# LoRA steps reordered, and the slot marks moved to GpSimd, in a fused MoE and LoRA kernel

**Profile.** The page is one execution under the profiler, slowest core; times in us unless marked ns, Lnnn a source line. Parts: engine busy times, 40 slices in busy tenths (PEclk is TensorE's granted clock), DMA queues, the critical chain, the costliest instruction groups (busy, mean ns, idle before and its releaser), DMA issues.

```text
span 279.5 us, 5205 instructions
## 1 busy us (share of the span) xinstructions
PE 259.4 (93%) x1217; PEld 213.3 (76%) x1217; DVE 231.9 (83%) x397; ACT 181.4 (65%) x331; POOL 147.2 (53%) x465
## 2 busy tenths in 40 slices
PE   7898999999999999999999999999997788767985
PEld 7667888988888888988888888888885566555862
DVE  4996879999999989899999999998786675576682
ACT  5953868777777777877767777775643452535542
POOL 0592762849495866707664444660079972660000
PEclk9997999999999999999999999999998997999999
DMA  6752033333323433332333312300000101100012
GB/s 201 272 174 90 4 114 113 115 113 114 113 113 128 143 143 141 122 117 113 114 113 113 106 34 85 113 1 0 2 1 0 39 0 40 39 38 38 0 40 75
DMA packets 7042, 23.96 MB, mean 86 GB/s; under 512 B 1136, under 2 KB 1648, under 8 KB 7024
## 3 DMA queue, kind: packets, MB, share of 16 engines
q1 hardware_dynamic: 6880, 23.50, 23.9%
q10 hardware_dynamic: 144, 0.26, 0.3%
HBM read 21.66 MB, written 2.10 MB: 85 GB/s over the span
## 4 chain that ended last, share of the span: by engine, by line
PE 84%; DVE 10%; ACT 3%; issue 2%; DVEq 0%; ACTq 0%
PE G L332 8%; PE G L333 8%; PE D L332 8%; PE G L334 8%; PE U L332 8%; PE U L333 8%; PE U L334 8%; PE D L333 8%; PE D L334 8%; DVE a_lo L791 2%; PE OB L442 2%; DVE g L803 2%; DVE z_lo L839 2%; PE OB L334 1%; PE HB L332 1%
## 5 line engine op out<-in xcount | busy, mean ns | idle before, releaser
L556 ACT ACTIVATE g<-G 128x512 f32<-128x512 f32 x110 | 65.9, 599 | 60.6 <-PE G L334 44.3
L978 POOL CAST xg<-x_hl 128x64 fp32r x256 | 70.7, 329 | 32.8 <-issue 32.8
L803 DVE TENSOR_TENSOR g<-g,U 128x512 f32<-128x512 f32 x98 | 67.2, 685 | 21.5 <-PE U L334 16.7
L791 DVE TENSOR_TENSOR a_lo<-g,a_hi 128x512 fp32r<-128x512 f32 x98 | 69.7, 712 | 0.1
L543 ACT ACTIVATE a_hi<-g 128x512 fp32r<-128x512 f32 x98 | 61.1, 623 | 0.7 <-DVE g L803 0.7
L1028 POOL TENSOR_TENSOR w_raw<-y 128x32 f32 x128 | 34.6, 309 | 28.8 <-DVE y L817 17.0
L785 DVE TENSOR_TENSOR w_lo<-w_raw,w_hi 128x512 fp32r<-128x512 f32 x62 | 43.9, 708 | 0.0
L537 ACT ACTIVATE w_hi<-w_raw 128x512 fp32r<-128x512 f32 x69 | 43.0, 623 | 0.0
L332 PE MATMUL D<-a_hi,w_hi 128*128 128x512 f32 (+1 forms) x92 | 33.4, 363 | 0.0
L333 PE MATMUL D<-a_lo,w_hi 128*128 128x512 f32 (+1 forms) x92 | 32.9, 358 | 0.0
L334 PE MATMUL D<-a_hi,w_lo 128*128 128x512 f32 (+1 forms) x92 | 32.8, 357 | 0.0
(11 more groups left out here) (169 smaller groups left out, 502.6 us busy)
## 6 DMA issues: line engine op xcount, KB each, us to landing
w_raw<-skill_w SPq DMA_DIRECT2D x23, 768.0 KB, 4.2
acc<-xT SPq DMA_DIRECT2D x8, 256.0 KB, 5.7
out_dram<-w_raw SPq DMA_DIRECT2D x8, 256.0 KB, 2.0
w_raw<-shared_w SPq DMA_DIRECT2D x2, 256.0 KB, 4.9
w_raw<-shared_w ACTq DMA_DIRECT2D x1, 256.0 KB, 2.9
cond_er<-condT SPq DMA_DIRECT2D x16, 4.0 KB
const_sb<-const SPq DMA_DIRECT2D x1, 216.0 KB, 5.9
const_sb<-const SPq DMA_DIRECT2D x1, 195.5 KB, 4.6
```

Of the source, the lines that this page charges most:

```text
L556: act.activation(g[(ring + j) % NB][:], G[j % 2][:], ACT.Gelu_apprx_tanh).then_inc(gelu_done, 1)
L791: dve.tensor_tensor(a_lo[a][:], U[q % 2][:] if early else g[a][:], a_hi[a][:].bitcast(f32), ALU.subtract).then_inc(alo_done, 1)
L803: dve.tensor_tensor(U[j % 2][:] if early else g[a][:], g[a][:], U[j % 2][:], ALU.mult).then_inc(mul_done, 1)
L978: last = pool.tensor_copy(x[:, :, i * S:(i + 1) * S], x_hl[:, :, ds(row[i], S)])
```

**Starting point.**

| what | value |
|---|---|
| time, median of 3 runs | 280.23 us (279.9 to 281.33) |
| the profiled execution: time, span | 281.28 us, 279.5 us |
| PE busy | 259.4 us (93%) |
| DVE busy | 231.9 us (83%) |
| ACT busy | 181.4 us (65%) |
| POOL busy | 147.2 us (53%) |
| chain that ended last | PE 84%, DVE 10%, ACT 3%, issue 2% |

**Computes.**

```python
# layer 0: for each expert, and for the shared one with weight 1
g = einsum('bsh,hi->bsi', x, gate_w); u = einsum('bsh,hi->bsi', x, up_w)
out += we[:, None, None] * einsum('bsi,ih->bsh', gelu(g) * u, down_w)
x = x + out
# layer 1
out = jnp.einsum('btc,oc->bto', x, W_base) + b_base
h = jnp.einsum('btc,erc->bter', x, As)
lora = jnp.einsum('bter,eor,be->bto', h, Bs, w)
x = x + out + lora * SCALING
```

**Change tried.** In the list of each engine the LoRA steps are placed anew. z of tile t is split in the step before its in products; the out product comes one step after the in products; the output of tile t is written in the step of its out product. In products may start before the former output is written, as the wait for OB stands behind the HB product. The first in products come in step 2 of unit 27 (before in step 1), the last woven ones in step 0 of unit 30. VectorE's sum of a pair lies between the weighing and the split of h. Apart from that, `mark_slots` goes from VectorE to GpSimd, between its split of x tile 4 and that of tile 5.

```diff
--- before.py
+++ after.py
@@ -57,6 +57,7 @@
 WC = GU + NB * H
 NC = 3
 WARM = 10
+MARK = 5
 CH = WC // NC
 
 
@@ -214,7 +215,7 @@
         o_done, out_ready = sem("o_done"), sem("out_ready")
         stored = [sem(f"stored{i}") for i in range(OUTS)]
         dve_step = sem("dve_step")
-        warm_ready = sem("warm_ready")
+        warm_ready, pos_ready = sem("warm_ready"), sem("pos_ready")
 
         block = ctx.enter_context(nc.Block())
 
@@ -427,9 +428,10 @@
                 pe.wait_ge(zlo_done, t + 1)
                 if t > 0:
                     pe.wait_ge(hlo_done, t)
-                    pe.wait_ge(out_ready, t)
                 z = (z_hi[t % 2][:], z_lo[t % 2][:])
                 product(HB[:], lora[0], z, True, True).then_inc(h_done, 1)
+                if t > 0:
+                    pe.wait_ge(out_ready, t)
                 product(OB[:], lora[1], z, True, False)
 
             def lora_out_product(t):
@@ -485,11 +487,13 @@
 
             unit(26, 1, "s", "f", 2, t=3)
             pe.wait_ge(lora_split, 1)
-            for v, t in ((27, 0), (28, 2), (29, 4)):
-                steps = [(0, lora_out_product, (t - 1,))] if t > 0 else []
-                unit(v, (v + 1) % 2, "s", "s", 2, t=v - 23, after_step=steps + [
-                    (1, lora_in_products, (t,)), (2, lora_out_product, (t,)), (3, lora_in_products, (t + 1,))])
-            unit(30, 1, "s", "s", 2, t=7, after_step=[(0, lora_out_product, (5,))])
+            unit(27, 0, "s", "s", 2, t=4, after_step=[(2, lora_in_products, (0,)), (3, lora_out_product, (0,))])
+            for v in (28, 29):
+                t = 2 * (v - 28) + 1
+                unit(v, (v + 1) % 2, "s", "s", 2, t=v - 23, after_step=[
+                    (0, lora_in_products, (t,)), (1, lora_out_product, (t,)),
+                    (2, lora_in_products, (t + 1,)), (3, lora_out_product, (t + 1,))])
+            unit(30, 1, "s", "s", 2, t=7, after_step=[(0, lora_in_products, (5,)), (1, lora_out_product, (5,))])
             down(30, 1, "s", 2, 2, (sh_hi, sh_lo))
             down(30, 1, "s", 2, 3, (sh_hi, sh_lo))
 
@@ -619,12 +623,12 @@
 
             unit(26, 1, between=[(0, split_lora, ())])
             act.wait_ge(bias_in, 16)
-            for v, t in ((27, 0), (28, 2), (29, 4)):
-                steps = [(1, output, (t - 1, OB))] if t > 0 else []
-                unit(v, (v + 1) % 2, between=steps + [
-                    (1, split_z, (t,)), (1, split_h, (t,)), (3, output, (t, OB)),
-                    (3, split_z, (t + 1,)), (3, split_h, (t + 1,))])
-            unit(30, 1, between=[(1, output, (5, OB)), (2, split_z, (6,))])
+            unit(27, 0, between=[(1, split_z, (0,)), (2, split_h, (0,)), (3, split_z, (1,)), (3, output, (0, OB))])
+            for v in (28, 29):
+                t = 2 * (v - 28) + 1
+                unit(v, (v + 1) % 2, between=[(0, split_h, (t,)), (1, split_z, (t + 1,)), (1, output, (t, OB)),
+                                              (2, split_h, (t + 1,)), (3, split_z, (t + 2,)), (3, output, (t + 1, OB))])
+            unit(30, 1, between=[(0, split_h, (5,)), (1, output, (5, OB)), (2, split_z, (6,))])
             high_part(first_step(30, "s") + NB - 1, 1)
             split_h(6)
             output(6, OB)
@@ -761,15 +765,7 @@
                 seen(step(dve.tensor_tensor(place, at_full, moved[:], ALU.add)))
                 seen(step(dve.tensor_tensor(
                     place_k[:], hot[:], place.unsqueeze(1).to_broadcast([P, K, E]), ALU.mult)))
-                step(dve.reduce_sum(pos[:], place_k[:], AX.X))
-
-            def mark_slots():
-
-                dve.wait_ge(const_rest_in, 16)
-                seen(count[0])
-                for k in range(K):
-                    dve.tensor_scalar(at_slot[:, k, :], const_sb[:, C_IOTA:C_ID], pos[:, k:k + 1], None, ALU.is_equal)
-                dve.tensor_copy(pos_rep[:], pos[:].unsqueeze(2).to_broadcast([P, K, P])).then_inc(slots_ready, 1)
+                dve.reduce_sum(pos[:], place_k[:], AX.X).then_inc(pos_ready, 1)
 
             count_units()
 
@@ -868,7 +864,7 @@
 
             unit(0, 1, ring=0, between=[(0, keep_halves, ()), (0, number_fulls, ()), (1, compare_units, ()),
                                          (2, name_experts, ()), (3, place_rows, ())])
-            unit(1, 0, ring=0, between=[(0, mark_slots, ()), (2, finish_shared, (0, 1, 0))])
+            unit(1, 0, ring=0, between=[(2, finish_shared, (0, 1, 0))])
             weighed = [0]
 
             def slot_weights_copied():
@@ -912,18 +908,18 @@
             unit(26, 1, between=[(1, finish_routed, (25, 0, "f")), (2, split_lora, ())])
             seen(scaled)
 
-            def lora_steps(j, t):
-
-                return [(j, split_z, (t,)), (j, weigh_h, (t, HB, HB[:])), (j, split_h, (t,))]
-
-            unit(27, 0, between=[(0, add_pairs, (0,)), (1, finish_shared, (26, 1, 3))] + lora_steps(1, 0)
-                 + [(2, add_pairs, (1,))] + lora_steps(3, 1))
-            unit(28, 1, between=[(0, add_pairs, (2,)), (1, finish_shared, (27, 0, 4))] + lora_steps(1, 2)
-                 + [(2, add_pairs, (3, 27))] + lora_steps(3, 3))
-            unit(29, 0, between=[(0, add_pairs, (4, 28)), (1, finish_shared, (28, 1, 5))] + lora_steps(1, 4)
-                 + [(2, add_pairs, (5, 29))] + lora_steps(3, 5))
-            unit(30, 1, between=[(0, add_pairs, (6,)), (1, finish_shared, (29, 0, 6, 7)), (2, add_pairs, (7,)),
-                                 (2, split_z, (6,))])
+            def scaled_h(j, t, finished=0):
+
+                return [(j, weigh_h, (t, HB, HB[:])), (j, add_pairs, (t + 1, finished)), (j, split_h, (t,))]
+
+            unit(27, 0, between=[(0, add_pairs, (0,)), (1, finish_shared, (26, 1, 3)), (1, split_z, (0,))]
+                 + scaled_h(2, 0) + [(3, split_z, (1,))])
+            unit(28, 1, between=scaled_h(0, 1) + [(1, finish_shared, (27, 0, 4)), (1, split_z, (2,))]
+                 + scaled_h(2, 2, 27) + [(3, split_z, (3,))])
+            unit(29, 0, between=scaled_h(0, 3, 28) + [(1, finish_shared, (28, 1, 5)), (1, split_z, (4,))]
+                 + scaled_h(2, 4, 29) + [(3, split_z, (5,))])
+            unit(30, 1, between=scaled_h(0, 5) + [(1, finish_shared, (29, 0, 6, 7)), (2, split_z, (6,)),
+                                                   (2, add_pairs, (7,))])
             low_part(first_step(30, "s") + NB - 1, 1)
             finish_shared(30, 1, 7, 8)
             weigh_h(6, HB, HB[:])
@@ -948,16 +944,30 @@
             pool.wait_ge(weights_ready, 1)
             w_all = wn[:, 2, :].unsqueeze(2).to_broadcast([P, K, P])
             pool.tensor_copy(w_rep[:, 0], w_all).then_inc(w_rep_done, 1)
-            pool.wait_ge(const_rest_in, 16)
-            pool.tensor_copy(ident[:], const_sb[:, C_ID:C_END])
             pool.wait_ge(w_rep_done, 1)
             pool.tensor_tensor(w_rep[:, 1], w_all, w_rep[:, 0].bitcast(f32), ALU.subtract).then_inc(rep_ready, 1)
 
-            for t in range(1, TILES):
+            def split_x(t):
+
                 pool.wait_ge(x_hi_done, t + 1)
                 c = slice(t * N, (t + 1) * N)
                 pool.tensor_tensor(x_hl[:, 1, c], acc[:, c], x_hl[:, 0, c].bitcast(f32), ALU.subtract
                                    ).then_inc(x_lo_done, 1)
+
+            def mark_slots():
+
+                pool.wait_ge(const_rest_in, 16)
+                pool.tensor_copy(ident[:], const_sb[:, C_ID:C_END])
+                pool.wait_ge(pos_ready, 1)
+                for k in range(K):
+                    pool.tensor_scalar(at_slot[:, k, :], const_sb[:, C_IOTA:C_ID], pos[:, k:k + 1], None, ALU.is_equal)
+                pool.tensor_copy(pos_rep[:], pos[:].unsqueeze(2).to_broadcast([P, K, P])).then_inc(slots_ready, 1)
+
+            for t in range(1, MARK):
+                split_x(t)
+            mark_slots()
+            for t in range(MARK, TILES):
+                split_x(t)
 
             pool.wait_ge(tables_ready, 1)
             pool.wait_ge(x0_lo_done, 1)
```

**Estimate beforehand.** TensorE was taken to bound the kernel nearly everywhere, never waiting between 40 and 204 us. 280.2 - 14 (tail) - 2 (first part) = 264.2 us, stated as 263.8; range 261 to 268 us.

**Outcome.** The edit saved 6.4% of the run time.

The changed kernel takes 262.14 us (median of 4 runs, 261.97 to 262.54), the kernel before, timed beside it, 280.06 us: a ratio of 0.936, 95% interval 0.933 to 0.938, or 17.9 us less. The profiled executions have spans of 279.5 and 260.2 us, 19.3 us apart; that is more than 17.9 because the profiled execution of the kernel before (281.28 us) had its clock low in three stretches of 3.4 us, a mean clock of 0.981, while in later executions of that kernel on one chip a mean of 0.987 or 0.988, which fits two such stretches, went with 279.5 to 280.1 us.

What follows compares the result with a forecast made beforehand.

Steps and rivals of the forecast that it cites:

- the 0.4 us taken off: Whole kernel: the terms summed to 264.2 us, and the prediction then said 263.8 us.
- the waits for z_lo would go, and the low clock behind them: Tail, six LoRA steps: splitting z a step earlier removes the waits and the clock dips, 14 us of 15 taken off.
- The waits, counted at 11.4 us: Tail: in products wait for the z_lo VectorE makes in the same step, six waits, 11.4 us in all.
- The low clock, counted at 3.6 us: Tail, 204 to 256 us: granted clock 0.93; if spent at half speed, 7% of 52 us, or 3.6 us.
- the way from h to the out product: Tail: 3.05 us from HB's start to h_lo's end, covered by fifteen products, 3.5 us, with 0.4 us to spare.
- the term of 2 us: First part: marking moved to GpSimd removes TensorE's 1.87 us wait; 2 us counted, with part of the clock dip.
- the marks ready at 21 to 21.7: First part: GpSimd marks from about 18.7, taking 2 to 3 us; TensorE would want the slots at 20.9.

**Why the prediction was right, and which term was too small.**

The forecast was 263.8 us, range 261 to 268, against 262.14 measured. Its own sum was 264.2; the 0.4 us taken off were given no reason.

The main cause of the 17.9 us: TensorE no longer stands ahead of the LoRA in products. In the trace before, it waited six times for z_lo, VectorE's low part of the LoRA input z, 11.4 us in total, because ScalarE and VectorE split z in the very step whose end the in products follow. Now z is split a step ahead, and from one in product to the next it takes 6.23 us where it took 8.2 to 9.8. With the new LoRA order alone the kernel took 266.03 us, 13.4 us less; with z split late again in the changed kernel it took 271.67 us, 9.5 us more. The clock has a share in the 17.9 us. Between executions whose mean granted clock was 1.0 (one of the kernel before, 276.68 us; two of the changed one, 261.97 and 262.03) the difference is 14.7 us, and the other 3.2 are stretches at the half clock that the kernel before has in most executions.

Step by step:

- That the waits for z_lo would go, and the low clock behind them: right. 11.4 us of waits and a granted clock of 0.93 became no wait and 1.00. The forecast took off 14 us here; the order alone gave 13.4 (11.1 to 15.5 by the interval of its ratio). The parts of these 14 us were not as forecast, and that they nearly cancel is luck. The waits, counted at 11.4 us, gave 12.8 in executions at a mean clock of 1.0 (276.68 against 263.88 us), as each wait costs TensorE some 0.27 us more than the idle time shown (a wait of 2.13 us made the way from one HB product to the next 8.64 us instead of 6.23). The low clock, counted at 3.6 us, was read from an execution of 281.28 us with two low stretches in the tail; each costs about 1.6 us, and the kernel's median of 280 us goes with one stretch fewer.
- That the way from h to the out product (weighing and split of h) would be covered by fifteen matmuls, with 3.05 us against 3.5: right, but nothing new. The forecast took the out product's place one step behind the in products for a part of the change; it lay there before too (HB at 222.97, out product at 226.56, 3.59 us). In the changed kernel the way took 2.95 us, and the out product started 3.46 us after HB, without a wait.
- The outputs and the wait for OB were not priced on their own in the forecast. With both put back a step late in the changed kernel, TensorE waited five times for the output and each distance was 6.97 us, 3.6 us in all; the time was 266.13 us, 4.0 more (the profiled executions lie 4.8 apart, of which 0.8 had been lost ahead of the edited steps). In the kernel before, the early z alone brought only 7.0 us, as one wait took the place of the other. What the new place of the pair sums gives was not measured alone.
- The marking of the slots, moved from VectorE to GpSimd: the mechanism was right, the term of 2 us was too small. The marking alone gave 3.3 us (1.0 to 5.1 by the interval of its ratio), and the gate product behind the table products came 3.1 us earlier in the trace. At a mean clock of 1.0 it gave 1.9 us (276.68 against 274.75, one execution each), so the wait was sized right, and what was too small was the part of the clock. The forecast had GpSimd's splits start at 13.5 us and the marks ready at 21 to 21.7. In fact they started at 11.47, as the wait for the constants that stood in front of them (2.34 us) moved behind four of them together with the marking; the marks were ready at 20.18 and TensorE lost nothing. The forecast read the splits' old start from the timeline and missed that the diff moves that wait. With the stretch at the half clock from 23.4 to 26.8 us gone too, the whole 1.87 us wait and some 1.2 us behind it were saved. With this term at 3.1 us the sum is 263.1 us.

The Trainium skill, "GPSIMD Engine Reference", section 4.1, says that an elementwise operation with two inputs takes GpSimd about twice as long as VectorE, and that one with a single input runs at roughly line rate. The traces agree on two inputs: a split of 512 columns took GpSimd 1.27 us (three in 3.80) against 0.69 on VectorE. For a single input they are no clean test: the marks of 312 columns took GpSimd 1.08 and 1.07 us, and VectorE 0.51 and 1.41. The whole marking took GpSimd 2.47 us and VectorE 3.11, and VectorE's last two operations, 1.41 and 1.34 us, each ended about 0.16 us behind one of GpSimd's splits. So a good part of what the marking cost VectorE was, by the trace, time in which GpSimd was splitting x; no run had VectorE mark while GpSimd was idle.

**What to carry to other kernels.**

When one engine's list waits at the same place in every round, look at which engines produce the operand in the same step, and move that work one step ahead in their lists; then check what frees the buffers, for the next wait in line may take over: here the output that empties OB took half of what was gained. Put the operation that empties a bank into the step of the product that fills it. To put each wait directly ahead of the one product that needs it costs nothing; that it gained anything here was not shown. When work goes to another engine, read its list anew from the first wait that moves with it: what stood behind that wait starts earlier.

**What the runs showed of the hardware.**

TensorE's granted clock fell to half, 1.2 of 2.4 GHz, at some waits and not at others as long. With the marking alone it fell at the end of the first wait, of 2.08 us (the matmuls behind it are 0.43 us apart), and not at two later ones of 2.15. The kernel before, in seven runs on one chip, took 276.68 us in a run with a mean granted clock of 1.0, 278.16 and 278.33 at 0.994, and 279.45 to 280.12 at 0.987 to 0.988, so each stretch at the half clock costs about 1.6 us there. On another chip the tie is looser: 278.01 to 279.58 us at 0.994. Waits of 2 us thus have a second price that comes and goes: the kernel before spread over 3.4 us, the changed one, with no such waits left, over 0.6.

The Trainium skill, "TensorE: Matmul & The Clock Gate", section "Wait — 56ns, not 53.3ns?", gives 426.7 ns from start to start for 512 columns at 1.2 GHz and 215.7 ns at 2.4 GHz. The trace agrees at the lower clock (0.43 us) and differs at the higher: it has 0.23 us (the three matmuls of an out product start at 219.52, 219.76 and 219.99, each with a weight load of its own). The measurement decides.

Some short operations of VectorE lasted until a split on GpSimd was over. A cast of 23 elements took 0.43 to 1.31 us over the eight traces and ended 0.02 to 0.04 us behind a split each time. VectorE's copy of the positions to 256 columns took 1.34 us in the kernel before and ended at 21.61, a split at 21.45; on GpSimd, with VectorE at two-input work, the same copy took 0.40 us. VectorE's two-input work beside the same splits (the product with U, 0.67 to 0.70 us) showed nothing of the kind. The times point to the two engines taking turns there; no run took the splits away to show it.
